# Opening of a retention-and-experts kernel reordered: first row block of x loaded alone, weights split in four blocks, one low part moved to GpSimd

### What is the reference?

```python
xn = layernorm(x)                                   # (2, 1024, 128)
q, k = rotary(xn @ Wq.T), rotary(xn @ Wk.T)         # 8 heads of 64
v, g = xn @ Wv.T, xn @ Wg.T                         # 8 heads of 128
ret  = causal, decayed (q k^T) v                    # per head, no softmax
y    = groupnorm(ret) * gn_weight + gn_bias
x2   = x + (silu(g) * y) @ Wo.T
e    = argmax((x2 swapped to tokens) @ centroids.T)
t    = layernorm(x2) * ln_g[e] + ln_b[e]
out  = x2 + relu(t @ W1[e] + b1[e]) @ W2[e] + b2[e] # then the residual of the expert layer
```

### Which lines change?

- Loads: x chunk 0 of both sequences in one DMA at the head of the queue, then the weights in blocks of 512, 512, 1024 and 1024 columns, with the identity behind the first block and x chunk 1 behind the second.
- VectorE: statistics of chunk 0 alone, then the low part of block 0, then chunk 0 is normalised here (`normalise_first`) and no longer on ScalarE; statistics of chunk 1 follow the low part of block 1; the wait for the table `c_in[1]` and a small copy move behind the first rotations.
- GpSimd: the low part of the last block (v's weights).
- ScalarE: a small Silu first of all; the first gate of chunk 0 is opened between the high parts of blocks 2 and 3, the other three behind block 3 and ahead of the normalisation of chunk 1.
- TensorE: the first two gate pairs of chunk 0 wait for block 0, the other two for block 1; v waits for GpSimd's part.

```diff
+W_PARTS = (slice(0, 512), slice(512, 1024), slice(1024, 2048), slice(2048, 3072))
@@ sync
-            for b in range(B):
-                sp.dma_start(x_all[:, b, 0:2, :], x_rows[:, b, 0:2, :]).then_inc(x_in_sem[0], 16)
-            sp.dma_start(cst[:, C_ID], const_in[:, C_ID]).then_inc(id_in, 16)
-            for i in range(3):
-                sp.dma_start(w_raw[:, 1024 * i:1024 * i + 1024], wqkvg_in[:, 1024 * i:1024 * i + 1024]).then_inc(w_in[i], 16)
+            sp.dma_start(x_all[:, :, 0, :], x_rows[:, :, 0, :]).then_inc(x_in_sem[0], 16)
+            for i, s in enumerate(W_PARTS):
+                sp.dma_start(w_raw[:, s], wqkvg_in[:, s]).then_inc(w_in[i], 16)
+                if i == 0:
+                    sp.dma_start(cst[:, C_ID], const_in[:, C_ID]).then_inc(id_in, 16)
+                elif i == 1:
+                    sp.dma_start(x_all[:, :, 1, :], x_rows[:, :, 1, :]).then_inc(x_in_sem[1], 16)
@@ gpsimd
-            rstd_x(0, slice(0, 2 * B))
+            rstd_x(0, slice(0, B))
+            rstd_x(1, slice(B, 2 * B))
+            values = W_PARTS[3]
+            pool.wait_ge(w_hi_done, 4)
+            pool.tensor_tensor(w_lo[:, values], w_raw[:, values], w_hi[:, values].bitcast(F32), ALU.subtract).then_inc(v_lo_done, 1)
@@ scalar
-            for i in range(3):
+            act.wait_ge(pool_init, 2)
+            act.activation(b1_cur[:, 0, :], half_row[:, 0:FC], ACT.Silu)
+            for i, s in enumerate(W_PARTS):
                 act.wait_ge(w_in[i], 16)
-                act.activation(w_hi[:, 1024 * i:1024 * i + 1024], w_raw[:, 1024 * i:1024 * i + 1024], ACT.Copy).then_inc(w_hi_done, 1)
+                act.activation(w_hi[:, s], w_raw[:, s], ACT.Copy).then_inc(w_hi_done, 1)
                 if i == 0:
-                    normalise_x(0)
-                elif i == 1:
                     x_high(0)
+                elif i == 2:
+                    open_gate(0, False, range(1))
+            open_gate(0, False, range(1, 4))
             normalise_x(1)
-            open_gate(0, False)
@@ tensor
                 for j in range(4):
-                    if not (isinstance(n, int) and n == 0):
+                    if isinstance(n, int) and n == 0:
+                        pe.wait_ge(w_lo_done, j // 2 + 1)
+                    else:
                         pe.wait_ge(rot_mul, 4 * n + j + 1)
...
-            pe.wait_ge(w_lo_done, 1)
             project_g(0, False)
-            pe.wait_ge(w_lo_done, 2)
+            pe.wait_ge(w_lo_done, 3)
             project_qk(0, sg_done, [1, 2, 3, 4])
-            pe.wait_ge(w_lo_done, 3)
+            pe.wait_ge(v_lo_done, 1)
             project_v(0, False, False)
@@ vector
+            def normalise_first():
+
+                eng.wait_ge(x_nb, 1)
+                for b in range(B):
+                    ins = eng.tensor_scalar(xn[:, b, :], x_all[:, b, 0, :], rs_x[:, b:b + 1], nb_x[:, b:b + 1], ALU.mult, ALU.add)
+                ins.then_inc(xn_done, 1)
+
-            x_stats(0, 0, 2)
-            for i in range(3):
+            x_stats(0, 0, 1)
+            for i, s in enumerate(W_PARTS[0:3]):
                 eng.wait_ge(w_hi_done, i + 1)
-                s = slice(1024 * i, 1024 * i + 1024)
                 eng.tensor_tensor(w_lo[:, s], w_raw[:, s], w_hi[:, s].bitcast(F32), ALU.subtract).then_inc(w_lo_done, 1)
                 if i == 0:
+                    normalise_first()
                     x_low(0)
+                elif i == 1:
+                    x_stats(1, 1, 2)
             eng.wait_ge(c_in[0], 48)
+            for i in range(4):
+                rotate(0, i)
+            x_stats(2, 2, NC)
+            x_low(1)
             eng.wait_ge(c_in[1], 16)
             eng.tensor_copy(before[:, 1, :], cst[:, C_BASE])
-            for i in range(4):
-                rotate(0, i)
-            x_stats(1, 2, NC)
-            x_low(1)
```

More of the change, by code:

```diff
@@ L197, in rotated_at @@
             return rot_k[:, odd, i // 2, :] if i % 2 else rot_q[:, i // 2, :]
-        x_in_sem = [sem(f"x_in_sem{i}") for i in range(2)]
+        x_in_sem = [sem(f"x_in_sem{i}") for i in range(3)]
         id_in = sem("id_in")
@@ L203, in preln_retention_moe_kernel @@
         c_in = [sem(f"c_in{i}") for i in range(2)]
-        w_in = [sem(f"w_in{i}") for i in range(3)]
+        w_in = [sem(f"w_in{i}") for i in range(len(W_PARTS))]
         small_in = sem("small_in")
@@ L209, in preln_retention_moe_kernel @@
         b_in = [sem("b1_in_sem"), sem("b2_in_sem")]
-        w_hi_done, w_lo_done = sem("w_hi_done"), sem("w_lo_done")
+        w_hi_done, w_lo_done, v_lo_done = sem("w_hi_done"), sem("w_lo_done"), sem("v_lo_done")
         x_var, x_rstd, x_nb = sem("x_var"), sem("x_rstd"), sem("x_nb")
@@ L271, in _ @@
             for b in range(B):
-                sp.dma_start(x_all[:, b, 2:NC, :], x_rows[:, b, 2:NC, :]).then_inc(x_in_sem[1], 16)
+                sp.dma_start(x_all[:, b, 2:NC, :], x_rows[:, b, 2:NC, :]).then_inc(x_in_sem[2], 16)
             sp.dma_start(cst[:, C_MASK.start:C_ALL], const_in[:, C_MASK.start:C_ALL]).then_inc(c_in[1], 16)
@@ L417, in rstd_x @@
                 pool.tensor_tensor(nb_x[:, c], mean_x[:, c], rs_x[:, c], ALU.mult).then_inc(x_nb, 1)
-            rstd_x(0, slice(0, 2 * B))
+            rstd_x(0, slice(0, B))
[3 more added lines that the diff above has]
+            pool.tensor_tensor(w_lo[:, values], w_raw[:, values], w_hi[:, values].bitcast(F32), ALU.subtract).then_inc(v_lo_done, 1)
             for i in range(4):
                 rotate(0, i)
-            rstd_x(1, slice(2 * B, NT))
+            rstd_x(2, slice(2 * B, NT))
             step(0, False, False)
@@ L450, in normalise_x @@
             def normalise_x(n):
[L451 to L454, removed]
+                act.wait_ge(xT_mm, n)
+                if isinstance(n, int) and n == 1:
+                    act.wait_ge(x_nb, 2)
                 for b in range(B):
@@ L470, in normalise_heads, with open_gate @@
                 return a
-            def open_gate(n, prev2):
-                for j in range(4):
+            def open_gate(n, prev2, pairs=range(4)):
+                for j in pairs:
                     act.wait_ge(g_mm, 4 * n + j + 1)
@@ L556, in _ @@
                 copy_qk(0, half)
-            act.wait_ge(x_nb, 2)
+            act.wait_ge(x_nb, 3)
             act.wait_ge(small_in, 64)
@@ L1084, in x_stats @@
             def x_stats(i, n0, n1):
-                eng.wait_ge(x_in_sem[i], 16 * B)
+                eng.wait_ge(x_in_sem[i], [16, 16, 16 * B][i])
                 for n in range(n0, n1):
```

### What did one profiled run look like?

One profiled execution on the slowest core, in us unless ns is written; L12 is line 12 of the kernel. 1 busy time (PEld: TensorE's weight loads), 2 busy tenths in 40 slices (PEclk: granted clock), 3 DMA queues, 4 the chain that ended last, 5 costly groups with the idle time before them and its releaser, 6 DMA issues.

```text
span 301.3 us, 7293 instructions
## 1 busy us (share of the span) xinstructions
PE 268.2 (89%) x2349; PEld 248.7 (83%) x2349; DVE 227.1 (75%) x785; ACT 163.0 (54%) x380; POOL 172.9 (57%) x199
## 2 busy tenths in 40 slices
PE   0799989999999999999999999998969319999990
PEld 0668968999998999999889989988968319999990
DVE  2589988786968787887779688785576816999990
ACT  2942484487349545744972584387173034666640
POOL 3064726851985597299639737972767501555552
PEclk9999999999999999999999999999977656999997
DMA  6999999999810001000000000000000033224300
GB/s 213 355 408 387 417 411 386 384 386 384 295 39 2 0 2 38 0 0 36 0 0 0 36 0 2 32 8 0 2 36 19 24 86 100 79 91 115 105 21 0
DMA packets 19211, 36.88 MB, mean 122 GB/s; under 512 B 2273, under 2 KB 8548, under 8 KB 18800
## 3 DMA queue, kind: packets, MB, share of 16 engines
q1 hardware_dynamic: 17680, 33.33, 31.4%
q0 software_dynamic: 1504, 3.22, 2.9%
HBM read 15.08 MB, written 21.92 MB: 123 GB/s over the span
## 4 chain that ended last, share of the span: by engine, by line
PE 70%; issue 10%; POOL 8%; ACT 3%; DMA 3%; DVE 3%; SPq 1%; POOLq 0%; DVEq 0%
PE bankU L719 10%; PE bankA L700 8%; POOL out L440 7%; PE bankU L655 6%; PE bankU L714 5%; PE bankA L680 2%; PE bankB L680 2%; PE bankB L728 2%; PE bankA L593 2%; PE bankC L728 2%; PE bankC L593 2%; PE bankA L594 2%; PE bankA L595 2%; PE bankB L593 2%; PE bankC L594 2%
## 5 line engine op out<-in xcount | busy, mean ns | idle before, releaser
L335 POOL TENSOR_TENSOR yT<-yT,sg 128x512 f32<-128x512 f32 x29 | 36.6, 1286 | 43.1 <-ACT yT L485 43.1
L468 ACT ACTIVATE z<-bankU,small 128x128 f32<-128x128 f32 x124 | 45.5, 486 | 26.8 <-POOL small L324 26.8
L319 POOL TENSOR_TENSOR small<-small,half_row 128x8 f32<-128x8 f32 (+3 forms) x34 | 41.5, 1219 | 25.3 <-DVE small L920 11.4
L440 POOL DMA_INDIRECT out<-sg,w_raw x23 | 22.3, 970 | 32.3 <-DVE sg L1178 32.0
L485 ACT ACTIVATE yT<-bankU,gn 128x256 f32<-128x256 f32 x64 | 30.0, 574 | 14.6 <-PE bankU L655 14.6
L917 DVE BATCH_NORM_STATS2 st_u<-bankU 128x6 f32<-128x128 f32 x128 | 26.9, 282 | 14.4 <-PE bankU L719 14.4
L719 PE MATMUL bankU<-v_sb,prob 128*128 128x128 f32 x256 | 32.6, 281 | 0.0
L719 PEld LDWEIGHTS bankU<-v_sb,prob 128*128 128x128 f32 x256 | 29.9, 191 | 1.8
L575 ACT ACTIVATE qkT<-w 128x512 f32 x23 | 14.5, 629 | 27.0 <-PE bankU L842 16.8
L1166 DVE TENSOR_SCALAR sg<-bankU,b_cur 128x128 f32<-128x128 f32 x92 | 25.9, 344 | 3.5 <-PE bankU L842 2.6
L329 POOL TENSOR_TENSOR rot_q<-rot_q,rot_sin 128x512 f32<-128x512 f32 x16 | 20.4, 1277 | 12.4 <-DVE rot_sin L911 12.4
(11 more groups left out here) (214 smaller groups left out, 724.6 us busy)
## 6 DMA issues: line engine op xcount, KB each, us to landing
bucket<-fill SPq DMA_DIRECT2D x8, 2112.0 KB, 21.1
w<-in_w SPq DMA_DIRECT2D x2, 2048.0 KB, 21.1
w_raw<-bucket SPq DMA_DIRECT2D x23, 132.0 KB, 2.2
w_raw<-in_wqkvg SPq DMA_DIRECT2D x3, 512.0 KB, 5.2
cst<-in_constants SPq DMA_DIRECT2D x1, 1536.0 KB, 9.5
bucket<-fill SPq DMA_DIRECT2D x1, 924.0 KB, 21.1
x_all<-in_x SPq DMA_DIRECT2D x2, 384.0 KB, 7.9
cst<-in_constants SPq DMA_DIRECT2D x1, 768.0 KB, 6.3
```

The lines of the kernel that those rows point to most:

```text
L319: return pool.tensor_tensor(out_ap, in_ap, half_row[:, 0:in_ap.shape[1]], ALU.pow)
L335: pool.tensor_tensor(y, y, sg[:, ds(n % 2, 1), 2 * j:2 * j + 2, :].rearrange("p a h n -> p (a h n)"), ALU.mult).then_inc(y_done, 1)
L440: pool.indirect_dma_start(out=out.rearrange("b t d -> (b t) d"), in_=eout[:, k % RING, :], in_offset=None, out_offset=bass.IndirectOffsetO ...
L468: a = act.activation(z[:, b, h * V:(h + 1) * V], bankU[b][h % 2][:, (h // 2) * V:(h // 2 + 1) * V], ACT.Identity, scale=rs_u[:, b, h:h + 1 ...
```

### How long did it take before?

| item | before |
|---|---|
| time, median of 3 runs | 301.95 us (301.85 to 302.05) |
| profiled execution, its own time | 303.16 us |
| its span | 301.3 us |
| mean granted TensorE clock | 0.955 |
| PE busy | 268.2 us (89%) |
| VectorE busy | 227.1 us (75%) |
| GpSimd busy | 172.9 us (57%) |
| ScalarE busy | 163.0 us (54%) |

### What did the forecast say?

The prediction took the chain before TensorE's first projection as the bound, with TensorE nearly without a pause behind it. First product near 8.0 us instead of 10.27 saves 2.2 us, nothing more further on: 299.8 us, range 299.0 to 301.0.

### Did it help?

Run time went down by 0.69%.

The kernel takes 300.13 us (299.61 to 300.19) after the change against 302.0 us before on the same chip: ratio 0.9931, 95% interval 0.9909 to 0.9953, that is about 2.1 us (1.4 to 2.7) saved; the two medians by themselves are 1.9 us apart. The changed kernel timed again gave 300.13 us against 301.9 us, ratio 0.9942 (0.9923 to 0.9961). The profiled execution took 299.61 us with a span of 297.7 us, that of before 303.16 us, 1.2 us above its median, so the difference of the two spans, 3.6 us, is more than the change is worth.

What follows compares the result with a forecast made beforehand.

Steps and rivals of the forecast that it cites:

- The main cause: Opening before TensorE's first projection: chain through first weight block, its high part and x's normalisation; first product 2.2 us sooner.
- The terms of the sum: Opening: statistics near 3.0 us, scale 5.6, first block by 4.5, low part 5.7, normalised 6.2, first product 8.0.
- That the lead would be kept: Behind the first projection: TensorE is nearly without a pause, so an earlier start should be kept to the end.
- The path to slower: At v: GpSimd's low part or a ScalarE wait costs some 3 us more than the start gains; 302.8 us; slower 0.05.
- What may eat it: Early 256-column products, slow until 14.46 us: if that moment doesn't move with the start, about 1 us of gain goes.
- The step that was incomplete: Behind the start: later blocks, GpSimd's low part of v and Silu's table load have slack; rotations follow TensorE, same lengths.

### Why was the prediction right?

The forecast was 299.8 us (299.0 to 301.0), by a start of the first gate product 2.2 us earlier. Measured were 300.13 us against 302.0 us, and the start moved from 10.27 to 8.02 us.

- The main cause. The opening was a chain from the first weight block (load, high part, low part) and, in parallel, from x (load, statistics, GpSimd's power, normalisation) to the first product, and TensorE hardly pauses afterwards. TensorE was 134.24 of 135 us busy between 80 and 215 us. Both branches were shortened, to within 0.15 us of each other (5.48 and 5.63 us), and the first product came 2.25 us sooner. Both were needed: with the first block at 1024 columns again the start was 9.86 us and the time 302.11 us; with the two chunks of x together again it was 9.24 us and 301.71 us.
- The terms of the sum, forecast and trace: statistics from 3.0 us, 3.07; scale ready 5.6 us, 5.63; first block in by 4.5 us, 4.13; its low part 5.7 us, 5.48; normalised at 6.2 us, 6.27; first product 8.0 us, 8.02. Each was a duration of the kernel before, halved or shifted by an issue, and GpSimd's power for two columns was estimated at 0.7 us and took 0.72. The only new operation in the chain, the normalisation on VectorE, took 0.60 us.
- That the lead would be kept. From the first rotation on it was: 1.80 us there and 1.78 us at the transposes of 180 us. Of the 2.25 us at the first product 0.45 were lost on the way to the rotation.
- The path to slower. The prediction feared that GpSimd's low part of v or a wait of ScalarE would hold v back. v's first product ran at 16.07 us, right behind those of q and k, so neither did. Its price doesn't fit its words: held back by 3 us more than the start gains, the kernel would have taken some 305 us; 302.8 us is the time with v held back by 3 us in all.
- What may eat it. The prediction allowed about 1 us if the moment at which the gate products shorten didn't move with the start. In the two profiled executions it moved from 14.7 to 13.3 us, 0.85 us less than the start, and the 24 products and the first bank of q took 0.45 us more. But it is no cost of the change: with the same start at 8.0 us the products shortened at 11.3, 11.3, 13.3 and 13.9 us in four executions (two of the changed kernel, one with a wait for a table put back, one with v's low part on VectorE). At 0.21 us for 256 columns TensorE runs at its level of 1.2 GHz. The granted-clock column reads 1.00 there even so (from 8 to 11 us), so in the opening the level has to be read from the durations. The Trainium skill, "TensorE: Matmul & The Clock Gate", section "Part 1: The HAM clock gate (the "warmup" mystery)", says that an idle array stands at the low level and that the number of slow matmuls at the start varies from run to run; these traces agree with both: all begin at 0.21 us, and about 14, 14, 23 and all 24 of the gate products were slow in the four executions.
- The step that was incomplete. The prediction said that everything behind the start had slack in this order, and did not say that this rested on one moved wait. Before, VectorE waited for the last constants table ahead of its first rotation, and the copy behind that wait ran at 15.33 us, only 0.5 us before the rotation had its data:

```profile
15.33 0.17 DVE L1106 COPY route<-cst 128x8 f32<-128x8 f32 x1 [2.94 <-DMA cst<-in_constants]
...
16.03 0.69 DVE L908 TENSOR_TENSOR rot_q<-bankA,cst 128x512 f32<-128x512 f32 x1 [0.53 <-PE bankA L595]
```

  With the wait put back ahead of the rotations the table came at 16.6 us, the first rotation at 16.72 us, and the kernel took 303.89 us, more than before the change (302.0 us, ratio 1.0054): the earlier start bought nothing. So the forecast held because the change moved this wait, a move that the prediction left out of its argument; undoing the move costs more than the whole gain. The table itself came later than before (16.6 against 15.2 us) because it was issued later (8.92 against 7.54 us, with one load more ahead of it); from issue to landing it took 7.6 and 7.7 us.
- GpSimd's low part of v had slack in the changed kernel as said: it took 2.39 us (2.5 forecast), ended at 14.48 us and was first needed at 16.07 us. Computed on VectorE it left the time at 300.39 us. It is not where the gain comes from.

Still open: with the table wait put back the time was 3.8 us above that of the changed kernel. In the traces 2.5 us of it are there at the first rotation, and 1.2 us more arise at the start of the experts' part, where the granted clock from 250 to 252 us is 0.50 instead of 1.00; why it returned to 1.00 later there was not tested. Nor was the small Silu that the change puts first on ScalarE taken out by itself.

### What carries over to other kernels?

Before moving up the start of a chain, list every wait that the engines pass before their first dependent work, and ask when it is really met: one that had half a microsecond of slack takes the whole gain once the start is two microseconds earlier. When two branches meet at the start, shorten both; undoing either one here gave back most of the time. And take the size of a small gain from repeated times, not from two spans: these showed 3.6 us for a change worth about 2, since the moments at which TensorE's clock rises differ between two executions.

### What did the runs show of the hardware?

A subtraction on VectorE held up small operations on GpSimd; VectorE's own took 1.22 and 1.23 us all the same. In the changed kernel the power of two columns took 0.72 us at 4.64 us, and the same operation 1.63 us at 10.22 us, while VectorE subtracted 128x1024 from SBUF into SBUF:

```profile
10.07 1.22 DVE L1117 TENSOR_TENSOR w_lo<-w_raw,w_hi 128x1024 fp32r<-128x1024 f32 x1
...
10.22 1.63 POOL L323 TENSOR_TENSOR small<-small,half_row 128x2 f32<-128x2 f32 x1 [4.59 <-DVE small L1103]
```

With v's low part on VectorE, a multiplication of two columns on GpSimd that began 0.02 us behind VectorE's subtraction (10.98 and 10.96 us) took 1.26 us instead of 0.19 and ended 0.05 us after it:

```profile
10.98 1.26 POOL L421 TENSOR_TENSOR small<-small 128x2 f32<-128x2 f32 x1
```

```profile
10.96 1.23 DVE L1114 TENSOR_TENSOR w_lo<-w_raw,w_hi 128x1024 fp32r<-128x1024 f32 x1 [0.84 <-ACT w_hi L551]
```

The Trainium skill, "SBUF — State Buffer", section "SBUF: two separate sides", says that a GpSimd operation and a VectorE `tensor_tensor` with both inputs in SBUF contend for one pair of ports, which whoever comes first holds for its whole instruction; these two rows agree. It cost nothing here, since the delayed scale was for chunk 1 and v's low part behind it still had slack.

With the table wait put back, a pause of 2.75 us on TensorE was followed by about 3 us at a granted clock of 0.50. It added almost nothing to the pause, because VectorE's rotations set the pace there: the kernel was 2.49 us behind the changed one at the first rotation and 2.54 us behind at 208 us.
